# Decoder block with a mixture of experts: the down projection in three products of split operands

## The edit

The down weights are split like those of up and gate, in the mixer: ScalarE makes the high part, GpSimd the low part, one expert for every four heads, and both are stored and loaded back. The gated rows, transposed in PSUM, are read by ScalarE for a high part and by VectorE for a low part, where VectorE alone copied them before. Down is nine fp32r matmuls. The ring holds both parts, so an expert comes in six pieces; the places of the later experts' down weights overlap the router's tables, and the loads for expert 2's down weights wait for the gates.

```diff
+            def store_down(e):
+                sp.wait_ge(dlo_ready, e + 1)
+                for i, part in enumerate((dhi, dlo)):
+                    sp.dma_start(dsplit_d[:, bass.ds(e, 1), i, :], part[:, :].bitcast(F32).unsqueeze(1))\
+                        .then_inc(dsplit_stored, 16)
...
+                store_down(i - 1)
+                load_down(i)
...
+                    if n == 4 and tables_read:
+                        sp.wait_ge(gates_ready, 1)
...
+            def low_down(e):
+
+                pool.wait_ge(dhi_ready, e + 1)
+                pool.tensor_tensor(dlo[:, :], draw[:, :], dhi[:, :].bitcast(F32), ALU.subtract).then_inc(dlo_ready, 1)
...
                     if r % 2 == 0:
                         low_parts(i - 1, r // 2)
+                    if r == 3:
+                        low_down(i - 1)
...
+            def high_down(e):
+
+                act_e.wait_ge(draw_in, 16 * e + 16)
+                act_e.activation(dhi[:, :], draw[:, :], ACT.Copy).then_inc(dhi_ready, 1)
...
+            def hidden_hi(j, r, free):
+                act_e.wait_ge(guT_full, j + 1)
+                if free:
+                    act_e.wait_ge(down_full, j - 1)
+                act_e.activation(guTh[:, r % 2, :, :], ps[:, 3, 0:FC * P].rearrange("p (c q) -> p c q", q=P),
+                                 ACT.Copy).then_inc(guT_hi, 1)
...
+            def hidden_lo(j, r):
+                dve.wait_ge(guT_hi, j + 1)
+                dve.tensor_tensor(guTl[:, r % 2, :, :], ps[:, 3, 0:FC * P].rearrange("p (c q) -> p c q", q=P),
+                                  guTh[:, r % 2, :, :].bitcast(F32), ALU.subtract).then_inc(guT_lo, 1)
...
-                    mm = pe.matmul(ps[:, 4 + r % 2, :], guT[0:k, r % 2, c, :],
-                                   wd[0:k, bass.ds(e, 1), c, :].squeeze(1), start=(c == 0), stop=(c == FC - 1))
+                    for i, (rows, part) in enumerate(((guTh, 0), (guTl, 0), (guTh, 1))):
+                        mm = pe.matmul(ps[:, 4 + r % 2, :], rows[0:k, r % 2, c, :],
+                                       wd[0:k, bass.ds(e, 1), part, c, :].squeeze(1),
+                                       start=(c == 0 and i == 0), stop=(c == FC - 1 and i == 2))
```

More of the change, by code:

```diff
@@ L128, in decoder_block @@
         xhi = at("xhi", [P, 2, EC * F], 171, F32R)
+        draw = at("draw", [P, FC * E], 182)
+        dlo = at("dlo", [P, FC * E], 182, F32R)
+        dhi = at("dhi", [P, FC * E], 188, F32R)
         NW = 4
-        PIECES = 5
+        PIECES = 6
         whl = at("whl", [P, NW, 2, 2, EC * F], 64, F32R)
-        wd = at("wd", [P, NW, FC, E], 152)
+        wd = at("wd", [P, NW, 2, FC, E], 152, F32R)
         CB = 176
@@ L210, in decoder_block @@
         gu = at("gu", [P, 2, F], 19)
-        guT = at("guT", [P, 2, FC, P], 22)
-        yo = at("yo", [P, 4, E], 25)
+        guTh = at("guTh", [P, 2, FC, P], 22, F32R)
+        guTl = at("guTl", [P, 2, FC, P], 25, F32R)
+        yo = at("yo", [P, 4, E], 28)
         ps = ctx.enter_context(nc.psum_tensor("ps", [P, 8, 512], F32))
         h3_d = nc.dram_tensor("h3_rows", [B * S, E], F32, kind="Internal").ap()
+        dsplit_d = nc.dram_tensor("split_down", [P, NX, 2, FC * E], F32, kind="Internal").ap()
         split_d = nc.dram_tensor("split_weights", [P, NX, 2, 2, EC * F], F32, kind="Internal").ap()
@@ L265, in decoder_block @@
         w_loaded = sem("w_loaded")
+        draw_in, dhi_ready, dlo_ready = sem("draw_in"), sem("dhi_ready"), sem("dlo_ready")
+        dsplit_stored = sem("dsplit_stored")
         gcol_ready = sem("gcol_ready")
@@ L270, in decoder_block @@
         act_ready, gu_ready = sem("act_ready"), sem("gu_ready")
-        guT_full, guT_ready = sem("guT_full"), sem("guT_ready")
+        guT_full, guT_hi, guT_lo = sem("guT_full"), sem("guT_hi"), sem("guT_lo")
         down_full, yo_ready = sem("down_full"), sem("yo_ready")
@@ L389, in store_split, with load_down @@
                         .then_inc(xsplit_stored[m], 16)
+            def load_down(e):
+                if not (isinstance(e, int) and e == 0):
+                    sp.wait_ge(dsplit_stored, 32 * e)
+                sp.dma_start(draw[:, :].unsqueeze(1), w_down[:, bass.ds(e, 1), :, :]
+                             .rearrange("p e c f -> p e (c f)")).then_inc(draw_in, 16)
+            def store_down(e):
[3 more added lines that the diff above has]
+                        .then_inc(dsplit_stored, 16)
             sp.wait_ge(qx_ready, TILES)
@@ L393, in _ @@
                 load_raw(0, m)
+            load_down(0)
             with sp.Fori(1, MH // NS) as i:
@@ L397, in _ @@
                     (store_split, load_raw)[r % 2](i - (r + 1) % 2, r // 2)
+                store_down(i - 1)
+                load_down(i)
             for m in range(2):
                 store_split(NX - 1, m)
+            store_down(NX - 1)
             def load_piece(e, n):
@@ L406, in load_piece, with load_expert @@
                 else:
-                    sp.dma_start(wd[:, e % NW, :, :], w_down[:, e, :, :]).then_inc(w_loaded, 16)
-            def load_expert(e):
+                    sp.dma_start(wd[:, e % NW, n - 4, :, :].rearrange("p c f -> p (c f)").bitcast(F32),
+                                 dsplit_d[:, e, n - 4, :]).then_inc(w_loaded, 16)
+            def load_expert(e, tables_read=False):
                 sp.wait_ge(w_loaded, 16 * PIECES * e)
                 for n in range(PIECES):
+                    if n == 4 and tables_read:
+                        sp.wait_ge(gates_ready, 1)
                     load_piece(e, n)
@@ L416, in _ @@
                 sp.wait_ge(xsplit_stored[m], 32 * NX)
+            sp.wait_ge(dsplit_stored, 32 * NX)
             sp.wait_ge(mixed, MH)
@@ L421, in _ @@
                 sp.dma_start(sum_t[:, t, :], X[:, t, :]).then_inc(x2_stored, 16)
-                if t % 3 == 2:
-                    load_piece(0, t // 3)
+                if t % 2 == 1 and t >= 5:
+                    load_piece(0, (t - 5) // 2)
             for e in range(1, NW):
-                load_expert(e)
+                load_expert(e, tables_read=(e == 2))
             sp.wait_ge(idx_ready, 1)
@@ L540, in _ @@
                         low_parts(i - 1, r // 2)
+                    if r == 3:
+                        low_down(i - 1)
             for m in range(2):
                 low_parts(NX - 1, m)
+            low_down(NX - 1)
             for t in range(TILES):
@@ L719, in widen_4 @@
                         high_parts(i, r - 2)
+                high_down(i)
             widen_4(0, first=True)
@@ L768, in _ @@
                 silu(j, j, j >= 2)
+                if j >= 1:
+                    hidden_hi(j - 1, j - 1, j - 1 >= 2)
                 rows_T(j + 1, (j + 1) % 4, j + 1 >= 2)
@@ L776, in _ @@
                     silu(4 * i + r, r, True)
+                    hidden_hi(4 * i + r - 1, (r - 1) % 4, True)
                     rows_T(4 * i + r + 1, (r + 1) % 4, True)
@@ L780, in _ @@
                 silu(j, j % 4, True)
+                hidden_hi(j - 1, (j - 1) % 4, True)
                 if j + 1 < SLOT_TILES:
@@ L783, in _ @@
                 rows_out(j - 1, (j - 1) % 4, True)
+                if j == SLOT_TILES - 1:
+                    hidden_hi(j, j % 4, True)
             rows_out(SLOT_TILES - 1, (SLOT_TILES - 1) % 4, True)
@@ L1006, in normalise @@
                         dve.wait_ge(xsplit_stored[m], 32 * NX)
+                    dve.wait_ge(dsplit_stored, 32 * NX)
                 dve.wait_ge(ln3["rstd"], t + 1)
@@ L1170, in _ @@
                 if j >= 1:
-                    rows_gu_T(j - 1, j - 1, j - 1 >= 2)
+                    hidden_lo(j - 1, j - 1)
                 gated(j, j, j >= 2)
@@ L1175, in _ @@
                 for r in range(4):
-                    rows_gu_T(4 * i + r - 1, (r - 1) % 4, True)
+                    hidden_lo(4 * i + r - 1, (r - 1) % 4)
                     gated(4 * i + r, r, True)
@@ L1179, in _ @@
             for j in range(4 * ROUNDS, SLOT_TILES):
-                rows_gu_T(j - 1, (j - 1) % 4, True)
+                hidden_lo(j - 1, (j - 1) % 4)
                 gated(j, j % 4, True)
@@ L1183, in _ @@
                     rows_lo(j + 1, (j + 1) % 4)
-            rows_gu_T(SLOT_TILES - 1, (SLOT_TILES - 1) % 4, True)
+            hidden_lo(SLOT_TILES - 1, (SLOT_TILES - 1) % 4)
         @block.tensor
@@ L1465, in hidden_T @@
                 if free:
-                    pe.wait_ge(guT_ready, j)
+                    pe.wait_ge(guT_lo, j)
                 for c in range(FC):
@@ L1472, in down @@
             def down(j, r, e, free):
-                pe.wait_ge(guT_ready, j + 1)
+                pe.wait_ge(guT_lo, j + 1)
                 if free:
```

## What the kernel has to compute

```python
x = x + attention(layernorm(x))
x = x + mixer(ctx, ctx, layernorm(x), ssm_kernel, D, 8)      # 32 heads of a long convolution
# experts: 8, the best 2 for each row, 352 hidden columns
for e in range(8):
    y = silu(xf @ w1[e].T) * (xf @ w3[e].T) @ w2[e].T
    out = out + cw[:, e:e + 1] * y
x = x + out
```

## The kernel as it stood

| | |
|---|---|
| median of three runs | 1055.39 us |
| span of the profiled execution | 1057.0 us |
| TensorE busy over the span | 899.7 us, 85% |
| VectorE busy over the span | 664.3 us, 63% |
| mixer, 420 to 660 us: TensorE, VectorE, ScalarE, GpSimd busy of 240 us | 191.35, 225.65, 40.30, 122.06 us |
| expert tiles, 755 to 905 us: the same of 150 us | 148.44, 38.49, 36.05, 68.20 us |
| granted TensorE clock, the two stretches | 0.94, 1.00 |

### Its profile

One profiled execution on the slowest core, in us unless ns is written; L12 is line 12 of the kernel. 1 busy time (PEld: TensorE's weight loads), 2 busy tenths in 40 slices (PEclk: granted clock), 3 DMA queues, 4 the chain that ended last, 5 costly groups with the idle time before them and its releaser, 6 DMA issues.

```text
span 1057.0 us, 16794 instructions
## 1 busy us (share of the span) xinstructions
PE 899.7 (85%) x5125; PEld 691.1 (65%) x5126; DVE 664.3 (63%) x1877; ACT 325.0 (31%) x912; POOL 307.5 (29%) x347
## 2 busy tenths in 40 slices
PE   4999998999999885977887877594899999999991
PEld 3787776778777764645555545364778778778770
DVE  6676877778686774899999999978222222222220
ACT  3453645555464552111111111130122222222220
POOL 4100001011010002744455552120344444444421
PEclk9998998999898977999999999695799999999995
DMA  8000000000000321444566543497547775644336
GB/s 329 1 2 1 2 2 2 0 0 0 1 2 1 144 97 50 166 154 155 190 203 203 174 166 111 163 332 299 206 71 212 215 205 108 182 72 72 65 40 179
DMA packets 34194, 120.99 MB, mean 114 GB/s; under 512 B 4320, under 2 KB 4320, under 8 KB 33440
## 3 DMA queue, kind: packets, MB, share of 16 engines
q1 hardware_dynamic: 25408, 99.93, 26.6%
q0 software_dynamic: 8736, 20.45, 10.6%
HBM read 78.68 MB, written 45.88 MB: 118 GB/s over the span
## 4 chain that ended last, share of the span: by engine, by line
PE 52%; DVE 29%; issue 10%; DMA 4%; ACT 2%; POOL 1%; SPq 1%; DVEq 1%; POOLq 0%; ACTq 0%
PE ps L1195 15%; PE ps L1458 14%; DVE QX L983 11%; PE ps L1478 9%; DVE terms L975 4%; PE ps L1252 3%; PE ps L1265 3%; DVE terms L978 3%; DMA wd<-w_down 2%; PE ps L1451 2%; DVE terms L971 1%; DVE sc L852 1%; PE ps L1205 1%; PE ps L1469 1%; PE ps L1279 1%
## 5 line engine op out<-in xcount | busy, mean ns | idle before, releaser
L1357 PE MATMUL ps<-kv,strip 128*128 128x320 f32 x640 | 192.2, 459 | 48.9 <-DVE terms L978 45.9
L1357 PEld LDWEIGHTS ps<-kv,strip 128*128 128x128 f32 x640 | 126.4, 201 | 114.5 <-issue 61.6
L1458 PE MATMUL ps<-whl,xgTh 128*128 x624 | 169.0, 353 | 3.3 <-DMA whl<-split_weights 1.8
L1458 PEld LDWEIGHTS ps<-whl,xgTh 128*128 128x128 f32 x624 | 108.5, 190 | 21.8 <-issue 21.8
L983 DVE TENSOR_REDUCE QX<-terms 128x2048 f32 (+1 forms) x32 | 119.4, 3731 | 0.9
L655 ACT ACTIVATE sc<-sc,nm 128x128 f32<-128x128 f32 (+1 forms) x256 | 112.8, 445 | 22.5 <-DVE nm L840 22.2
L1478 PE MATMUL ps<-wd,guT 128*128 (+1 forms) x234 | 107.0, 593 | 0.8 <-DVE guT L1157 0.8
L1155 DVE COPY guT<-ps 128x256 f32<-128x256 f32 x39 | 16.6, 425 | 135.7 <-PE ps L1469 135.7
L1458 PE MATMUL ps<-whl,xgTl 128*128 x312 | 101.0, 324 | 0.0
L460 POOL TENSOR_TENSOR rs<-ve,mhalf 128x2 f32<-128x2 f32 x16 | 11.4, 712 | 266.2 <-DVE ve L803 266.2
L521 POOL TENSOR_TENSOR kv<-cx 128x1280 f32 (+1 forms) x32 | 74.5, 2338 | 46.2 <-PE ps L1357 46.2
(11 more groups left out here) (174 smaller groups left out, 1689.6 us busy)
## 6 DMA issues: line engine op xcount, KB each, us to landing
whl<-split_weights SPq DMA_DIRECT2D x32, 704.0 KB, 6.1
split_weights<-xhi SPq DMA_DIRECT2D x16, 704.0 KB, 3.2
split_weights<-xlo SPq DMA_DIRECT2D x16, 704.0 KB, 4.9
strip<-kern_pad SPq DMA_DIRECT2D x32, 256.0 KB, 4.2
cx<-ctx_rev SPq DMA_DIRECT2D x1, 6144.0 KB, 18.1
wd<-w_down SPq DMA_DIRECT2D x8, 768.0 KB, 11.1
xraw<-w_up SPq DMA_DIRECT2D x8, 704.0 KB, 4.2
xraw<-w_gate SPq DMA_DIRECT2D x8, 704.0 KB, 4.6
```

Source lines behind the costliest of these rows:

```text
L1357: mm = pe.matmul(convolved(r)[:, B * lo:B * lo + B, 0:PAIRS], strip[:, r, P * (lo - m):P * (lo - m) + P], kv[:, r, B * m:B * m + B, :], st ...
L1458: mm = pe.matmul(ps[:, bank_w, 0:F], rows[:, r % 2, c, :], whl[:, bass.ds(e, 1), m, part, F * c:F * c + F].squeeze(1), start=(c == 0 and i ...
```

## Forecast, written ahead of the run

TensorE was taken to set the pace in the expert stage, VectorE in the mixer. From 1055.4 us, minus 19 for down, plus 8 for the mixer, gave 1044 us, 80% range 1036 to 1053.

## Measured

The edit saved 1.4% of the run time.

The kernel went from 1055.77 to 1040.39 us (medians of four runs each, compared on the same chip): ratio 0.9863, 95% interval 0.9839 to 0.9887, or 15.4 us less. The profiled execution's span is 1038.7 us, where that of before was 1057.0 us.

What follows compares the result with a forecast made beforehand.

Steps and rivals of the forecast that it cites:

- Nine products are shorter than three: Expert stage, down: nine matmuls at 233 ns replace six passes of 430 ns, so 2.09 us instead of 2.58 us.
- TensorE can use it: Expert stage: the next tile can start earlier, since up to 0.6 us are free before its first weight load.
- The low part of the next tile's rows: Expert stage: ready at 906.61 us, before the first weight load at 907.24 us, so up to 0.6 us free.
- The split of the gated rows by ScalarE and VectorE: Expert stage: this work fits under the gate matmuls; no time was charged for it.
- The size of the gain: Expert stage: 0.49 us less per tile, over 39 tiles 19 us off the path.
- The mixer's price: Mixer: eight new GpSimd subtractions, 3.47 us each, each catch one VectorE strip update at about 1 us: 8 us.
- The other costs: Extra stores and loads have slack: GpSimd and queue run heads ahead, first two experts' weights come early; no time charged.

## Afterwards

### Why the prediction was right, and which term was off

The forecast was 1044 us, in a range of 1036 to 1053: 19 us gained in the expert stage and 8 us lost in the mixer. The kernel takes 1040.39 us, after 1055.77 us. The main cause is as forecast: the down projection takes 2.09 us of TensorE's time in a tile and not 2.58 us, on the path that sets the end. With down alone put back to three fp32 matmuls, and everything else of the change kept, the kernel took 1058.0 us, 2 us more than before the change.

- **Nine products are shorter than three.** The step was to price an fp32r matmul of 512 columns by the 160 ns that one of 352 columns takes in up, 233 ns, so 2.09 us for nine. The chain shows 2.09 us. The Trainium skill, "FP8 and Floating Point Precision", section "TensorE Precision Notes", says that true fp32 takes four passes through the array. The ratio in this case's traces comes near that, if an fp32r matmul is one pass, which no row shows: an fp32 matmul is recorded as two instructions of 430 ns, 860 ns against 233 ns, 3.7 times. By these times three fp32r products (0.70 us) are cheaper than one fp32 product.
- **TensorE can use it.** The low part of the next tile's rows was to be ready in time; it is, 0.35 us ahead. The split of the gated rows by ScalarE and VectorE was to fit under the gate matmuls; it does, in one tile of the trace 0.94 us ahead of down. The last tile has no gate beside it: there TensorE waits 1.51 us for VectorE's low part (`1013.73` below), where before the change it waited 0.80 us for VectorE's copy.
- **The size of the gain, a term that was a little too large.** 39 tiles at 0.49 us make 19.1 us; the stage became 15.5 us shorter. From the gating of the second tile to that of the last, a tile takes 6.76 us in the mean after 7.18 us, so these 37 tiles gave 15.7 us and not 18.1. Most tiles take 6.6 to 6.7 us, but some take longer, one of them 7.48 us. There the weight load between down and the next up came late, by the timeline of the kernel after: `910.80`, 0.86 us in which the weight loads stood idle and waited for nothing the profile shows ("issue"). Seven such gaps, the two longest among them, lie where TensorE's loop over four tiles starts its next round. With down in fp32 passes a tile took its old 7.18 us, so the gaps come with the nine matmuls or with the shorter tile, which no run separates; what makes them stays open. The rest of the 3.6 us is at the ends: the last tile took 0.2 us longer, for the wait named above, and the first up matmul to the second tile's gating took 0.5 us longer, with no cause shown.

```profile
910.80 0.31 PEld L1511 LDWEIGHTS ps<-whl,xgTh 128*128 128x128 f32 x2 [0.86 <-issue]
...
1013.73 0.49 PE L1532 MATMUL ps<-wd,guTh 128*128 x1 [1.51 <-DVE guTl L1210]
```

- **The mixer's price, the step that failed.** The forecast said that each of GpSimd's eight new subtractions (the low part of an expert's down weights) follows a product of GpSimd and should catch one strip update, at about 1 us: 8 us. The strip update is VectorE's short instruction, 0.35 us, that updates the convolution's strip after a head's reduction. The mechanism holds, but nearly all of the catches do not happen: the mixer became 1.3 us longer, and without the subtractions the kernel took 1039.78 us, only 0.6 us less. GpSimd's low parts for up and gate catch an update because they wait for ScalarE's high part, which is made only when VectorE's reduction has begun, so they start 1.94 us into it. The new one has its high part a head earlier, and in six of the seven heads that have an update to catch it starts about with the 3.74 us reduction, takes 3.46 us and ends 0.4 us or more before the update. Only one head lost its 0.94 us in the trace: there the product was released later, and the subtraction started 1.56 us into the reduction. The eighth subtraction comes after the last update. With another 1.83 us of GpSimd work ahead of each subtraction the update took up to 3.18 us and the kernel 1051.37 us, 11.0 us more.
- **Which work is held.** GpSimd's product (628.28 to 630.60 us) ran beside VectorE's product out of PSUM (1.48 us, as in the other heads), while the strip update, which reads two tiles of SBUF, waited out GpSimd's subtraction. The Trainium skill, "SBUF — State Buffer", section "SBUF: two separate sides", describes the pair of ports that both engines share as a lock held for the whole instruction, which a VectorE instruction with two SBUF inputs needs against a GpSimd instruction that reads SBUF. The trace agrees: with the longer GpSimd work the update ended 0.14 us after GpSimd's subtraction (582.94 against 582.80 us).
- **The other costs.** Stores and loads of the split down weights were said to have slack. No run takes them out alone, but with the fp32 passes put back all that is left of the change costs 2 us (0.2 to 3.6 by the interval), and in that trace the mixer alone is 2.0 us longer than before (236.21 against 234.24 us), as two of its heads lost 0.9 us each.

So the result is better than forecast by 3.6 us mainly because an error of 6.7 us in the mixer outweighs one of 3.6 us, the other way, in the expert stage. That the two partly cancel was luck.

### What to carry to other kernels

Where TensorE sets the pace, price a product by what the rows show for one matmul of each type and column count: three fp32r products of split operands took 0.81 of the time of one fp32 product here. Before charging added GpSimd work to VectorE, find the VectorE instruction that it would hold and lay the two side by side: what counts is when the new instruction is released and when it ends, not how much GpSimd work there is in all. A margin of 0.4 us is thin; another 1.83 us of work ahead of each subtraction cost 11 us over the mixer's heads.

### What was not expected of the hardware

VectorE's strip update of 0.35 us took 3.17 us when GpSimd's subtraction began 0.39 us ahead of it: the short one waits for nearly all of the long one. And with nine fp32r matmuls in place of three fp32 ones, gaps of up to 0.86 us came before some weight loads, and 37 tiles together took 2.4 us more than their matmuls' times promised; the profile names no cause.
